# A transformer kernel on eight cores: Q of the last token block made inside the attention, and sums of squares by column groups

**Profile.** How to read it: one execution, slowest core, us unless ns; L and a number is a source line. 1 busy time by engine, 2 the same in 40 slices (tenths; PEclk the granted TensorE clock), 3 DMA queues, 4 the chain that set the end, 5 groups by cost and what they waited for, 6 DMA issues and landing times.

```text
span 1344.7 us, 22491 instructions; the slowest of 8 cores (1326.9 to 1344.7 us)
## 1 busy us (share of the span) xinstructions
PE 1140.7 (85%) x7565; PEld 510.8 (38%) x7661; DVE 792.0 (59%) x1236; ACT 887.1 (66%) x1073; POOL 146.2 (11%) x209
## 2 busy tenths in 40 slices
PE   3877778697998999888889999999999789798984
PEld 1455556453443443222212222222222345566663
DVE  3644779845213201355665777776777754687874
ACT  2664566544334132999989999999999334565644
POOL 4220011202101000000010101010100200011001
PEclk9898999999999999899989999999999889899998
DMA  9953378959702000300101112211312643466753
GB/s 188 220 100 83 79 150 145 182 106 135 163 1 63 0 1 3 125 32 1 45 4 40 40 40 52 60 40 40 71 40 77 112 110 95 73 132 149 148 113 126
DMA packets 169823, 113.72 MB, mean 85 GB/s; under 512 B 135648, under 2 KB 149728, under 8 KB 169200
## 3 DMA queue, kind: packets, MB, share of 16 engines
q1 hardware_dynamic: 143568, 56.13, 20.6%
q0 software_dynamic: 26144, 56.15, 17.7%
HBM read 68.79 MB, written 25.17 MB: 70 GB/s over the span
## 4 chain that ended last, share of the span: by engine, by line
PE 40%; ACT 29%; issue 10%; DVE 7%; DMA 5%; DVEq 5%; SPq 2%; ACTq 0%; POOL 0%; POOLq 0%
ACT PT L1518 25%; PE PS L674 9%; PE PS L1217 8%; PE PS L626 7%; PE PS L1230 4%; DMA f1hT<-f1hb 2%; SPq L1108 2%; PE PS L685 2%; PE PS L1497 2%; DMA f1wcn<-cw 2%; PE PS L1391 2%; DMA f2hT<-f2hb 1%; PE PS L1449 1%; DVEq L896 1%; PE PS L1242 1%
## 5 line engine op out<-in xcount | busy, mean ns | idle before, releaser
L1518 ACT ACTIVATE PT<-PS,biasP 128x1024 bf16<-128x1024 f32 (+1 forms) x416 | 501.4, 1340 | 9.5 <-PE PS L1497 9.3
L1497 PE MATMUL PS<-Q,K 64*128 64x512 bf16 x1024 | 203.0, 385 | 44.4 <-ACT PT L1518 36.4
L1449 PE MATMUL PS<-PT,vals 128*64 128x512 bf16 x1024 | 155.7, 395 | 0.1
L1497 PEld LDWEIGHTS PS<-Q,K 64*128 64x128 bf16 x1024 | 46.8, 93 | 213.2 <-issue 213.1
L674 PE MATMUL PS<-f1hT,wcn 128*128 128x256 bf16 x768 | 99.7, 294 | 29.1 <-DMA f1hT<-f1hb 25.8
L1535 DVE RECIPROCAL sums<-sums 128x512 f32<-128x512 f32 x32 | 107.3, 3353 | 2.3
L674 PE MATMUL PS<-f2hT,wcn 128*128 128x256 bf16 x768 | 92.0, 280 | 8.1 <-DMA f2hT<-f2hb 7.6
L674 PEld LDWEIGHTS PS<-f1hT,wcn 128*128 128x128 bf16 x768 | 79.2, 105 | 46.1 <-issue 31.3
L1461 PE MATMUL PS<-PT,ones_c 128*32 128x512 bf16 x1024 | 88.8, 392 | 0.0
L674 PEld LDWEIGHTS PS<-f2hT,wcn 128*128 128x128 bf16 x768 | 75.6, 100 | 20.3 <-issue 8.8
L1526 DVE COPY sums<-PS 128x512 f32<-128x512 f32 x32 | 22.1, 691 | 102.6 <-PE PS L1461 102.5
(11 more groups left out here) (249 smaller groups left out, 1665.7 us busy)
## 6 DMA issues: line engine op xcount, KB each, us to landing
f1xl<-xs POOLq DMA_DIRECT2D x22, 512.0 KB, 9.1
x1d<-f1xl POOLq DMA_DIRECT2D x16, 512.0 KB, 6.0
xr<-x1d SPq DMA_DIRECT2D x16, 512.0 KB, 3.7
x2d<-xr SPq DMA_DIRECT2D x16, 512.0 KB, 3.3
f2xl<-x2d POOLq DMA_DIRECT2D x16, 512.0 KB, 4.6
y<-f2xl POOLq DMA_DIRECT2D x16, 512.0 KB, 3.6
wpf<-Wpj SPq DMA_DIRECT2D x4, 1024.0 KB, 8.2
f1wcn<-cw POOLq DMA_DIRECT2D x2, 1024.0 KB, 18.7
```

The lines of the kernel that those rows point to most:

```text
L1449: mm = pe.matmul(PS[64 * h:64 * h + 64, o:o + QBL], vals[:, v:v + 64], raised(pp, i), start=(k == 0), stop=(k == KT - 1), tile_position=(0 ...
L1497: mm = pe.matmul(PS[0:128, o:o + QBL], KB[kt // 4][64 * h:64 * h + 64, ko:ko + 128], QB[qb][64 * h:64 * h + 64, p * QBL:(p + 1) * QBL], st ...
L1518: act.activation(PT[g % NPT][:, 0:w], PS[0:128, o:o + w], AF.Exp, bias=biasP[:, p:p + 1], scale=0.125).then_inc(sem("t_exp"), 1)
```

**Old kernel.**

| | us |
|---|---|
| median of 3 runs | 1341.94 (1341.78 to 1342.12) |
| the profiled execution, its own time | 1346.22 |
| its span on the slowest core | 1344.7 |
| TensorE busy (matmul) | 1140.7 (85%) |
| ScalarE busy | 887.1 (66%) |
| VectorE busy | 792.0 (59%) |
| GpSimd busy | 146.2 (11%) |

**Task.**

```python
def ffn(x):                        # three cycles on the same x; gf from the mean over tokens
    out = x
    for _ in range(3):
        tf = coupling_net(out)     # 1024 -> 1024 -> 512 -> 256 -> 1, gelu between, sigmoid at the end
        coupling = 0.1 + adaptive_range * (0.7 * gf + 0.3 * tf - 0.5) * 2.0
        out = out + coupling * twist(out)
    return out

def attn(x):                       # 16 heads of 64; lora(x, W, b, A, B) = x @ W + b + x @ A @ B * 2
    q, k, v = split_heads(lora(x, W_qkv, b_qkv, A_qkv, B_qkv))
    p = softmax(q @ k.T / 8)
    return lora(join_heads(p @ v), W_proj, b_proj, A_proj, B_proj)

x = x + 0.5 * ffn(layernorm(x))
x = x + attn(layernorm(x))
x = x + 0.5 * ffn(layernorm(x))
```

**Change tried.** The middle stage no longer makes Q of the last token block (block 3). Its eight tiles are made in the first eight pairs of the attention, one in each, between the groups of scores; VectorE copies them from PSUM, squares them, and the bound of that block is put together step by step in the pairs up to the eleventh. The softmax bias thus comes twice: `biasP` from all of K and Q of blocks 0 to 2, and `bias3`, from all of K and Q of block 3, for the last eight pairs. The sums of squares that stay in the middle stage (seven of eight) are made by products that stand in four column groups of TensorE, four results of 16 rows instead of one, and VectorE takes four maxima. The merges share a PSUM bank with the tiles of Q. Loads and additions of the rows that the projection is added to start later and are spread out. The tables `VAL`, `SUMS` and `ONE`, which say at which group the other products of a pair stand, have a second version for the first eight pairs, and the raised scores lie in other buffers there.

```diff
@@ -74,16 +74,17 @@
             yield "mk", b, p
             if b == 2 and p in (2, 6):
                 yield ("selk" if p == 2 else "selq"), 1
-        for p in range(CH):
-            yield "mq", b, p
-            if p == 3:
-                yield "selk", b
+        if b == 2:
+            for p in range(CH):
+                yield "mq", b, p
+                if p == 3:
+                    yield "selk", b
         for i in range(8):
             yield "mv", b, i
             if b == 2 and i == 4:
                 yield "low", 3
             if i == 3:
-                yield "selq", b
+                yield ("selq", 2) if b == 2 else ("selk", 3)
 
 
 def mid_head():
@@ -97,14 +98,16 @@
             yield "mq", b, p
 
 
+LATE_B = NQB - 1
 OUT = {x: i for i, x in enumerate(x for x in mid_order() if x[0] in ("mk", "mq", "mv"))}
+NOUT = len(OUT)
 TAIL = {8: (1, 1, 1, 1, 2, 2, 2, 2, 2), 9: (1, 1, 2, 2, 3, 13), 10: (1, 1, 1)}
 LATE = 2
 HEAD = list(mid_order())[:sum(sum(gaps) for gaps in TAIL.values())]
 
 
 FIRST = sum(x[0] in ("mk", "mq", "mv") for x in HEAD)
-BANK = {j: 512 * (j % 4) if j < FIRST else (0, 512, 1024, 1536, 3072)[(j - FIRST) % 5] for j in range(24 * NQB)}
+BANK = {j: 512 * (j % 4) if j < FIRST else (0, 512, 1024, 1536, 3072)[(j - NOUT) % 5] for j in range(NOUT)}
 BEHIND = {j: max((i for i in range(j) if BANK[i] == BANK[j]), default=-1) for j in BANK}
 
 
...
@@ -472,11 +475,15 @@
 
     wpf = kb("wpf", [128, 6 * D], F32, 4)
     Wp = kb("Wp", [128, CH * D], BF16, 74)
-    PT = [kb("PT%d" % i, [128, (3 - i % 2) * QBL], BF16, o) for i, o in enumerate((122, 128, 125, 31, 28, 33))]
-    NPT = len(PT)
+    PT = [[kb("PT%d_%d" % (late, i), [128, (3 - i % 2) * QBL], BF16, o) for i, o in enumerate(homes)]
+          for late, homes in enumerate(((122, 128, 125, 57, 54, 134), (122, 128, 125, 31, 28, 33)))]
+    NPT = len(PT[0])
+    sql = [kb("sql%d" % i, [128, QBL], BF16, o) for i, o in enumerate((59, 52))]
+    ones_l = kb("ones_l", [1, 128], F32, 35)
+    bias3 = kb("bias3", [128, H // 2], F32, 208.25)
     sums = kb("sums", [128, QBL], F32, 202)
     raw = kb("raw", [128, QBL], F32, 204)
-    other = kb("other", [128, QBL], F32, 206)
+    other = [kb("other%d" % i, [128, QBL], F32, o) for i, o in enumerate((136, 206))]
     ApT_sb = kb("ApT_sb", [8, D], BF16, 70)
     Bp_sb = kb("Bp_sb", [8, D], BF16, 72)
     BP = kb("BP", [128, D], F32, 130)
...
@@ -1169,7 +1178,7 @@
         js = [last]
         if last >= FIRST:
             n = (last - FIRST) % 4 + 1
-            if n < 4 and last < 24 * NQB - 1:
+            if n < 4 and last < NOUT - 1:
                 return
             js = range(last - n + 1, last + 1)
         for j in js:
@@ -1237,10 +1246,12 @@
             if i >= 2:
                 pe.wait_ge(sem("bmx"), i - 1)
             for p in range(CH):
-                h = p // 4
-                pe.wait_ge(sem("sqd"), 2 * i + h + 1)
-                mm = pe.matmul(PS[0:16, bank:bank + QBL], selq[:, 16 * p:16 * (p + 1)],
-                               sqs[h][:, (p % 4) * QBL:(p % 4 + 1) * QBL], start=(p == 0), stop=(p == CH - 1))
+                h, g = p // 4, group(p)
+                if p % 4 == 0:
+                    pe.wait_ge(sem("sqd"), 2 * i + h + 1)
+                mm = pe.matmul(PS[g:g + 16, bank:bank + QBL], selq[:, 16 * p:16 * (p + 1)],
+                               sqs[h][:, (p % 4) * QBL:(p % 4 + 1) * QBL], start=(h == 0), stop=(h == 1),
+                               tile_position=(0, g))
                 if p % 4 == 3:
                     mm.then_inc(sem("sel"), 1)
 
@@ -1282,7 +1293,7 @@
             act.activation(to, PS[0:128, BANK[j]:BANK[j] + 512], AF.Copy).then_inc(sem("ev"), 1)
             if what == "mv" and b == 0 and p == 1:
                 load_table(act, TABLE_LN_EXP)
-            if what == "mv" and b == 3 and p == 5:
+            if what == "mv" and b == 3 and p == 4:
                 act.wait_ge(sem("bound"), BD_PROD)
                 act.activation(sq32[0:16, 7:8], sq32[0:16, 6:7], AF.Ln)
                 act.drain()
@@ -1301,18 +1312,20 @@
     def dve_bmax(dve, b, w):
         bank = QSB if w else KSB
         dve.wait_ge(sem("sel"), 4 * b + 2 * w + 2)
-        dve.reduce_max(bmax[0:16, 4 * w + b:4 * w + b + 1], PS[0:16, bank:bank + QBL], axis=AX.X
-                       ).then_inc(sem("bmx"), 1)
+        for i in range(4):
+            at = 4 * (NQB * w + b) + i
+            last = dve.reduce_max(bmax[0:16, at:at + 1], PS[32 * i:32 * i + 16, bank:bank + QBL], axis=AX.X)
+        last.then_inc(sem("bmx"), 1)
 
     def dve_mid(dve):
         dve.memset(ones_f[:], 1.0)
         for b in range(NQB):
-            for w in range(2):
+            for w in range(2 if b < LATE_B else 1):
                 dve_squares(dve, b, w)
                 dve_bmax(dve, b, w)
         dve.drain()
         for w in range(2):
-            dve.reduce_max(sq32[0:16, 4 + w:5 + w], bmax[0:16, 4 * w:4 * w + 4], axis=AX.X)
+            dve.reduce_max(sq32[0:16, 4 + w:5 + w], bmax[0:16, 4 * NQB * w:4 * (NQB * w + NQB - w)], axis=AX.X)
         dve.drain()
         dve.tensor_tensor(sq32[0:16, 6:7], sq32[0:16, 4:5], sq32[0:16, 5:6], ALU.mult
                           ).then_inc(sem("bound"), 1)
@@ -1327,12 +1340,17 @@
         dve.wait_ge(sem("bound"), BD_BC)
         dve.tensor_copy(biasP[:], PS[0:128, LOWB:LOWB + H // 2]).then_inc(sem("bound"), 1)
 
-    MERGE = ({6: 0, 10: 1}, {7: 0, 11: 1})
+    MERGE = ({12: 0, 14: 1}, {12: 0, 14: 1})
+    LATE_Q = ({6: (0, 1, 2, 3), 7: (4, 5), 10: (6, 7)}, {6: (0, 1), 9: (2, 3, 4, 5), 10: (6, 7)})
     ONE = ({6: (0, 1), 7: (2, 3), 10: (4, 5), 11: (6, 7)}, {7: (0, 1), 9: (2, 3), 11: (4, 5), 12: (6, 7)})
-    VAL = ({3: (0,), 4: (1,), 8: (2, 3), 11: (4,), 13: (5,), 14: (6,), 15: (7,)},
-           {4: (0,), 5: (1,), 8: (2, 3), 10: (4,), 13: (5,), 14: (6,), 15: (7,)})
-    SUMS = ({5: (0, 1), 6: (2,), 9: (3, 4), 12: (5,), 14: (6, 7)},
-            {5: (0, 1), 6: (2,), 10: (3,), 11: (4,), 13: (5, 6), 15: (7,)})
+    ONE_FIRST = {6: (0, 1), 7: (2, 3), 10: (4, 5), 11: (6,), 12: (7,)}
+    VAL = (({3: (0,), 4: (1,), 8: (2,), 9: (3,), 11: (4,), 13: (5,), 14: (6,), 15: (7,)},
+            {4: (0,), 6: (1,), 7: (2,), 8: (3,), 11: (4,), 13: (5, 6), 15: (7,)}),
+           ({3: (0,), 4: (1,), 8: (2, 3), 11: (4,), 13: (5,), 14: (6,), 15: (7,)},
+            {4: (0,), 5: (1,), 8: (2, 3), 10: (4,), 13: (5,), 14: (6,), 15: (7,)}))
+    SUMS = (({5: (0, 1), 8: (2, 3), 11: (4, 5), 14: (6, 7)}, {5: (0, 1), 8: (2, 3), 11: (4, 5), 14: (6,), 15: (7,)}),
+            ({5: (0, 1), 6: (2,), 9: (3, 4), 12: (5,), 14: (6, 7)},
+             {5: (0, 1), 6: (2,), 10: (3,), 11: (4,), 13: (5, 6), 15: (7,)}))
     SUMB = 3072
 
     def group_halves(pp, n):
...
@@ -1370,18 +1388,21 @@
         pe.wait_ge(sem("ap"), 32)
         if half:
             pe.wait_ge(sem("wb"), 2 * kc + 1)
+        else:
+            pe.wait_ge(sem("ev"), NOUT + kc + 1)
         pe.matmul(PS[0:128, o:o + 512], ApT_sb[0:8, kc * 128:(kc + 1) * 128],
                   Bp_sb[0:8, half * 512:(half + 1) * 512], start=True, stop=True).then_inc(sem("wb_mm"), 1)
 
-    def dve_merge(dve, kc):
-        dve.wait_ge(sem("wpf%d" % (kc // 2 % 3)), 16 * (kc // 6 + 1))
-        for half in range(2):
-            o = free_bank(kc)
-            to = kc * D + half * 512
-            wp = kc % 6 * D + half * 512
-            dve.wait_ge(sem("wb_mm"), 2 * kc + half + 1)
-            dve.scalar_tensor_tensor(Wp[:, to:to + 512], PS[0:128, o:o + 512], 2.0, wpf[:, wp:wp + 512],
-                                     ALU.mult, ALU.add).then_inc(sem("wb"), 1)
+    def dve_merge(dve, kc, half):
+
+        o = free_bank(kc)
+        to = kc * D + half * 512
+        wp = kc % 6 * D + half * 512
+        if half == 0:
+            dve.wait_ge(sem("wpf%d" % (kc // 2 % 3)), 16 * (kc // 6 + 1))
+        dve.wait_ge(sem("wb_mm"), 2 * kc + half + 1)
+        dve.scalar_tensor_tensor(Wp[:, to:to + 512], PS[0:128, o:o + 512], 2.0, wpf[:, wp:wp + 512],
+                                 ALU.mult, ALU.add).then_inc(sem("wb"), 1)
 
     def pe_proj(pe, gi, o, parts=range(CH)):
 
@@ -1463,15 +1484,88 @@
         if KT // 2 - 1 in js:
             mm.then_inc(sem("t_add"), 1)
 
+    def pe_late_q(pe, p, parts):
+
+        o, xb = free_bank(p), LATE_B * CH * QBL
+        if 0 in parts and p:
+            pe.wait_ge(sem("t_raw"), p)
+        for kc in parts:
+            pe.matmul(PS[0:128, o:o + QBL], Wq[:, w1_at(kc, p):w1_at(kc, p) + 128],
+                      XT[:, xb + kc * QBL:xb + (kc + 1) * QBL], start=(kc == 0), stop=False)
+        if CH - 1 in parts:
+            g = group(p)
+            c = 256 + 128 * (p // 4)
+            pe.matmul(PS[0:128, o:o + QBL], Ball[g:g + 9, c:c + 128], tq[LATE_B % 2][g:g + 9, :],
+                      start=False, stop=True, tile_position=(g, 0)).then_inc(sem("o_mm"), 1)
+
+    def dve_late_q(dve, p):
+
+        o = free_bank(p)
+        part = QB[LATE_B][:, p * QBL:(p + 1) * QBL]
```

(139 more changed lines are left out.)

**Outcome.** Run time went down by 2.4%.

The changed kernel took 1310.44 us (1309.7 to 1311.22, 4 runs) against 1341.86 us before (1340.16 to 1342.12, 4 runs): a ratio of 0.9761, 95% interval 0.9728 to 0.9794, or 31.4 us less by the two medians, which alone give 0.9766. That is inside the predicted range, near its low end, and 7.6 us under the predicted 1318 us. Where one die of the chip ran at a lower granted clock and longer, as in one of five executions of the last experiment (1386.26 us), the execution is left out of the time.

A forecast was written before the change was run, and what follows sets the result against it. TensorE was taken to bound the middle stage, ScalarE's exponentials the attention (about 15.6 us a pair). Middle-stage savings of 24.6 us, plus 2 from later loads, minus 3 for added work, gave about 24 us less: 1318 us, between 1309 and 1329.

The forecast's parts named there:

- a sum of squares would fall to about 0.55 us: Middle stage: the seven sums of squares that remain go to four column groups, each saving about 1.27 us.
- the wait for ScalarE would swallow the gain of the two sums ahead of it: Middle stage: TensorE's 5.1 us wait swallows the gain of two sums; the other five leave 6.4 us.
- the softmax bound would move off the path: End of the middle stage: the first three blocks' bound ends under the last V tiles, removing TensorE's 1.9 us wait.
- the first eight pairs of the attention would lose about 3 us: Attention: some 17 us of added TensorE work just fits; 0.4 us a pair plus granted clock 0.96 cost about 3 us.
- the ninth pair: Pair after the first eight: it lost about 5 us of ScalarE's time beside GpSimd's work; later loads give back 2 us.
- The strongest way to a slower kernel: First eight pairs: VectorE queueing makes TensorE wait 3.5 us each, 28 us in all, about 1346 us; chance of slower 0.05.

The follow-up runs named there:

- the last experiment: The changed kernel with the first three loads of rows started together and GpSimd's three additions in a row: 1314.6 us, ratio 0.9784 to the kernel before.

**Why the prediction was right in direction and short in size.**

**The main cause.** The kernel became 31.4 us faster because the middle stage, in which TensorE is the limit (busy 94.6 of the 95.4 us up to the last product of V), became 27.1 us shorter (123.7 to 96.6 us from the first sum of squares to the first exponential), while the attention, which took over Q of the last block, took about as long (508.2 and 506.7 us). The 27.1 us are the terms that the rows of before give: eight tiles of Q at 1.81 us, 14.5 us (14.6 by the 1.83 us that eight products take in the chain); one sum of squares less, 1.82 us; seven sums at 0.54 instead of 1.82 us, 9.0 us; and 1.65 instead of 3.31 us between the last product of V and the first exponential. That is 26.9 us. The column groups alone, put into the kernel before, shortened the stretch by 10.4 us on three cores and by 8.8 to 9.4 us on five, which had a lower granted clock for a while, and the kernel by 0.8% (ratio 0.9922, interval 0.9894 to 0.995). From the 113.3 us of those three cores to the 96.6 us of the changed kernel it is another 16.7 us, which is what Q's tiles (14.5), its sum in column groups (0.54) and the shorter gap (1.66) come to; so the larger part of the gain is Q's.

**Right: a sum of squares would fall to about 0.55 us.** That was read from another line that already used four column groups, eight products in 0.55 us. Measured: 0.54 us. The Trainium skill, on the page "TensorE: Matmul & The Clock Gate" (section "Why this matters for your kernels"), says that small outputs placed at different 32-partition offsets of PSUM land in different column groups of the array and run at once, with 2.38 times the rate for three of 32 columns each. The trace agrees and goes further with four: 1.82 to 0.54 us is 3.4 times.

**Wrong: the wait for ScalarE would swallow the gain of the two sums ahead of it.** This step cost the prediction 2.5 us. TensorE's wait of 5.1 us for `tq`, the low-rank factor of a block of tokens that ScalarE copies from PSUM, was taken for one that ends at a time of its own. The chain shows that it begins with TensorE: its last closing product (the low-rank one that ends a tile) releases ScalarE's copy, two normalisations and four copies to `tq` follow, and the last of these releases TensorE. With only those two sums put back into one column group the stretch grew by 2.6 us and the wait stayed at 5.1 us. The chain of before, followed back past the wait, has the same order: TensorE's closing products end at 427.92, ScalarE's `xn` and `tq` follow, and TensorE goes on at 433.22:

```profile
427.55 0.37 PE PS L1181 x2
...
428.46 0.30 ACT xn L785
...
432.49 0.59 ACT tq L1259
...
433.22 0.58 PE PS L1185
```

Had this been read so, the sum for the stretch would have been 27.1 instead of 24.6 us.

**Right, but for its last steps: the softmax bound would move off the path.** 1.9 us were forecast from TensorE's wait for it; the gap between the last product of V and the first exponential shrank by 1.66 us, and the wait is gone. The bound's broadcast (0.23 us) and copy (0.18 us) still stand behind the last product of V, in the chain that ended last.

**Right in size, in part by luck: the first eight pairs of the attention would lose about 3 us.** An attention pair is one of 32 passes over two heads, and 15.6 us is the pace that ScalarE's exponentials set. The eight took 132.1 instead of 129.3 us, though TensorE had about 17 us more to do there (on the slowest cores 124.4 against 107.2 us); most of the added products fit under the exponentials. But the 0.4 us a pair of the forecast was worked out from no row, and the 2.8 us are a difference of two things. The seven pairs behind the first took 16.0 to 16.9 us at a granted clock of 1.00, together 5.1 us more than at 15.6. Against that, the kernel before had lost 1.5 us in one of those seven on every core but one, which lost it twice, in pairs of 17.1 us at a granted clock of 0.90, and the changed kernel lost none. Nor had TensorE room everywhere: with half of the Q products left out, 6.5 us of TensorE's work less, the eight pairs gained back only 2.2 us. What stayed lies at the step from an even to an odd pair, where the chain runs on TensorE through merge, late bound and values before the scores that ScalarE waits for; an average busy share cannot show that, and which of these products costs most was not tried.

**Mis-sized: the ninth pair.** 2 us were forecast, 2.8 us came on the median core (18.4 to 15.6). The 5 us of lost ScalarE time behind that forecast are those of the slowest core in a window of 26.6 us, which is longer than one pair: its ninth and tenth pairs took 20.3 and 17.2 us. The reason given, that GpSimd's additions slow VectorE's normalisation, holds for part of it. Before, four copies of 418 ns took 7.6 us while GpSimd made three additions in 7.3 us; after, they took 1.7 us; with the three loads and additions at once again, the copies took 5.5 us on one core, and the pair lost 1.2 us (median). At a granted clock of 1.00 the pair took 18.0 us before (two cores), 15.6 after and 16.4 to 16.9 with the additions back (five cores): of 2.3 us, 0.8 to 1.3 come back with them, and what gave the rest was not separated. The Trainium skill, on the page "SBUF — State Buffer" (section "SBUF: two separate sides"), says that VectorE and GpSimd share a pair of SBUF ports which is locked for a whole instruction, so that the loser waits it out, and that a fp32 copy inside SBUF is of the kind that takes the pair. The trace agrees: by the chain of the kernel before, three of the four copies took about as long as one of GpSimd's additions (2.35 to 2.53 us), and the fourth, behind the last addition, 0.42 us:

```profile
671.21 2.19 DVE other L1531
673.40 2.49 DVEq L1532
...
675.90 2.49 DVE other L1531
...
678.41 0.42 DVE other L1531
```

**Not counted: the granted clock.** The other 23 pairs gained 1.4 us (360.3 to 358.9), 1.1 of it in the tenth (16.9 to 15.8). Before, the tenth took 16.7 to 17.2 us on the six cores whose granted clock was 0.91 to 0.94 there, and 15.6 us on the two where it was 1.00; after, it was 1.00 and 15.8 us on all eight. With the attention as before and only the column groups changed, five of eight cores had 15.6 us, so not all of this is the change's. For the first eight pairs the record is clearer: in the changed kernel and three variants of it no core of 32 had a second to eighth pair under 1.00, while 13 of 16 cores had one at 0.90 in the two kernels whose attention does not make Q. TensorE was busier there after (124.4 of 132.2 us) than before (107.2 of 127.7); that this is why its clock held was not tested by itself.

**Open: the second network.** In the profiled executions it is 5.7 us shorter (293.1 to 287.4 us), which nothing in the prediction said. Its instructions are nearly the same, and the granted clock differs, 0.93 on the slowest core before and 0.95 after (windows from the last exponential to the end, before and then after: stretch, length, busy us of PE, PEld, DVE, ACT and POOL, granted clock, DMA share, GB/s):

```profile
1047.10:1344.70 297.60, 242.63 (x1675) 155.35 (x1702) 200.26 (x369) 143.62 (x256) 28.91 (x36) 0.93 0.52 116
```

```profile
1018.80:1308.90 290.10, 238.95 (x1703) 153.34 (x1702) 200.23 (x369) 144.15 (x256) 28.55 (x36) 0.95 0.54 119
```

Three variants of the changed kernel, timed beside other executions of the kernel before (median 1344.26 us), had 290.6, 290.8 and 292.4 us there, and the old attention with column groups 292.5 us. So most of it looks like a difference between executions, not an effect of the change; what sets the clock there was not settled. The profiled execution before took 1346.22 us, 4.4 us more than the timed median, so that the two profiled executions differ by 35.8 us and the timed medians by 31.4. Of these 31.4 us the middle stage and the attention account for 28.6; where the other 2.8 us lie is open. So of the 7.6 us by which the forecast was short, the wait for `tq` makes 2.5, the attention about 2.5 (1 us longer by the forecast, 1.5 us shorter as measured), and the rest is not placed.

**The strongest way to a slower kernel** (copy, square and merges queueing on VectorE behind the normalisation, TensorE waiting some 3.5 us a pair) did not come: behind the first one, a pair of the first eight took 16.0 to 16.9 us.

**What to carry to other kernels.**

Where one stage is held by TensorE and the next by ScalarE, moving products across the border can pay most of their time: here some 16 us of products left a full stage, and the eight pairs that took them grew by 2.8 us (by 4.2 us against the 127.9 us of the kernel with the column groups alone). Before you write off a gain because a wait stands behind it, follow the chain past the wait: if it starts with the engine that waits, the wait moves along. And when an engine runs at 94% of a stretch, look at where in each round its products stand: here taking away 6.5 us of them returned only 2.2 us. And compare the granted clock pair by pair before you put a gain down to the work: one stretch at 0.90 was worth 1.5 us here.

**What the runs showed of the hardware.**

Four column groups of 16 rows with 512 columns ran at 0.54 us for eight products against 1.82 us in one group, 3.4 times the rate. A copy of 32x512 fp32 between SBUF buffers on VectorE grew from 418 to 1895 ns on average beside GpSimd's additions of 128x1024 fp32, while those additions took 2.35 to 2.53 us there and 2.34 to 2.61 us after the change: the slowing falls almost wholly on VectorE. An attention pair of 15.6 us at a granted clock of 1.00 took 17.1 us at 0.90.
